# A selective scan on VectorE: the order of products, scans and row sums within sixteen pieces is rewritten

## The diff under test

VectorE's inner loop is taken apart into functions (`scan`, `beside`), and from the second run of each image on their calls stand in a written order of 16 pieces. The same instructions run with the same waits; TensorE's, ScalarE's and GpSimd's orders are untouched. The first run keeps the old order.

```diff
@@ -1455,39 +1455,60 @@
                     dve.wait_ge(b_full.sem, b_full.at(b, t + 1))
                     v.tensor_tensor(vk, ring(G, t), vk, ALU.mult).then_inc(v_ready.sem, 1)
 
+                def scan(t):
+
+                    r, n = divmod(t, NSTATE)
+                    q, i = divmod(r, 3)
+                    gk, ak, vk = ring(G, t), ring(A, t), two_banks(V_BANK[t % 2])
+                    dve.wait_ge(v_ready.sem, v_ready.at(b, t + 1))
+                    dve.wait_ge(a_ready.sem, a_ready.at(b, t + 1))
+                    if i > 0:
+                        dve.wait_ge(*saved(b, t - NSTATE))
+                    hk, dk, wk = (gk[:, ::-1], ak[:, ::-1], vk[:, ::-1]) if q % 2 else (gk, ak, vk)
+                    v.tensor_tensor_scan(hk, dk, wk, CARRY[:, n:n + 1] if i > 0 else 0.0, ALU.mult, ALU.add)\
+                        .then_inc(scanned.sem, 1)
+
+                def beside(t):
+
+                    r, n = divmod(t, NSTATE)
+                    if n == Y_AT and r >= 1 and not joined(r - 1):
+                        y_run(r - 1)
+                    if n in BY_DVE:
+
+                        dve.wait_ge(scanned.sem, scanned.at(b, t + 1))
+                        dve.wait_ge(c_full.sem, c_full.at(b, by_dve(t) + 1))
+                        v.tensor_tensor(ring(A, t), ring(G, t), two_banks(C_BANK), ALU.mult).then_inc(ch_dve.sem, 1)
+                    if t == REST_AT:
+                        split_rest(2, XP_BANK[2])
+                    if t == REST_LO_AT:
+                        split_lo(2)
+                    if r + 1 < RUNS and n == slot(r, FIRST_LOG1P_AT, LOG1P_AT):
+                        log1p(r + 1)
+                    if r + 1 < RUNS and n == slot(r, FIRST_DLT_AT, DLT_AT):
+                        dlt(r + 1)
+                    if r + 1 < RUNS and n == slot(r, FIRST_CUMSUM_AT, CUMSUM_AT):
+                        cumsum(r + 1)
+
                 times_b(0)
-                for r in range(RUNS):
-                    q, i = divmod(r, 3)
-                    for n in range(NSTATE):
-                        t = r * NSTATE + n
-                        gk, ak, vk = ring(G, t), ring(A, t), two_banks(V_BANK[t % 2])
-
-                        dve.wait_ge(v_ready.sem, v_ready.at(b, t + 1))
-                        dve.wait_ge(a_ready.sem, a_ready.at(b, t + 1))
-                        if i > 0:
-                            dve.wait_ge(*saved(b, t - NSTATE))
-                        hk, dk, wk = (gk[:, ::-1], ak[:, ::-1], vk[:, ::-1]) if q % 2 else (gk, ak, vk)
-                        v.tensor_tensor_scan(hk, dk, wk, CARRY[:, n:n + 1] if i > 0 else 0.0, ALU.mult, ALU.add)\
-                            .then_inc(scanned.sem, 1)
-                        if t + 1 < PIECES:
-                            times_b(t + 1)
-                        if n == Y_AT and r >= 1 and not joined(r - 1):
-                            y_run(r - 1)
-                        if n in BY_DVE:
-
-                            dve.wait_ge(scanned.sem, scanned.at(b, t + 1))
-                            dve.wait_ge(c_full.sem, c_full.at(b, by_dve(t) + 1))
-                            v.tensor_tensor(ak, gk, two_banks(C_BANK), ALU.mult).then_inc(ch_dve.sem, 1)
-                        if t == REST_AT:
-                            split_rest(2, XP_BANK[2])
-                        if t == REST_LO_AT:
-                            split_lo(2)
-                        if r + 1 < RUNS and n == slot(r, FIRST_LOG1P_AT, LOG1P_AT):
-                            log1p(r + 1)
-                        if r + 1 < RUNS and n == slot(r, FIRST_DLT_AT, DLT_AT):
-                            dlt(r + 1)
-                        if r + 1 < RUNS and n == slot(r, FIRST_CUMSUM_AT, CUMSUM_AT):
-                            cumsum(r + 1)
+                for t in range(NSTATE):
+                    scan(t)
+                    times_b(t + 1)
+                    beside(t)
+                times_b(NSTATE + 1)
+                for r in range(1, RUNS):
+                    def pieces(*steps):
+                        for step, n in steps:
+                            if r * NSTATE + n < PIECES:
+                                step(r * NSTATE + n)
+
+                    pieces((scan, 0), (scan, 1), (times_b, 2), (times_b, 3), (scan, 2), (beside, 2),
+                           (scan, 3), (times_b, 4), (beside, 3), (scan, 4), (times_b, 5), (beside, 4),
+                           (scan, 5), (times_b, 6), (beside, 5), (scan, 6), (times_b, 7), (beside, 6), (times_b, 8),
+                           (scan, 7), (scan, 8), (times_b, 9), (beside, 8),
+                           (scan, 9), (times_b, 10), (beside, 9), (times_b, 11),
+                           (scan, 10), (scan, 11), (times_b, 12), (times_b, 13),
+                           (scan, 12), (scan, 13), (beside, 12), (times_b, 14), (beside, 13), (times_b, 15),
+                           (scan, 14), (scan, 15), (times_b, 16), (times_b, 17))
                 v.tensor_scalar(ZG[0:C, :], X1[:, :], small(MG + 1), small(RSTD + 1), ALU.subtract, ALU.mult)\
                     .then_inc(zg_ready.sem, 1)
                 y_run(RUNS - 1)
```

## The computation

```python
dA = dlt[..., None] * A_log[None, :, :, None, :]
phi = jnp.exp(-jnp.cumsum(dA, axis=3))
dbx = dlt[..., None] * jnp.swapaxes(b, 2, 3)[:, :, None] * xs[..., None]
h = phi * jnp.cumsum(dbx / (phi + 1e-12), axis=3)
y = jnp.einsum('bkdln,bknl->bkdl', h, c) + Ds[None, :, :, None]
```

## Where the time went without the edit

| | before |
|---|---|
| median of three runs | 5109.8 us |
| profiled execution, its own time | 5109.48 us |
| its span | 5107.7 us |
| busy over the span: VectorE / GpSimd / ScalarE / TensorE | 86% / 75% / 70% / 70% |
| in 53 us of the scan stage (821 to 874 us): VectorE / GpSimd / ScalarE / TensorE busy | 52.41 / 50.35 / 40.45 / 35.35 us |
| mean granted clock of TensorE there, and over the span | 0.97, 0.946 |
| one product with B (L1456), mean of 1152 | 941 ns |
| one scan (L1470), with carry / without | 1808 / 1748 ns |
| broadcast of one row (L1085, two matmuls), in the scan stage at 746 us | 0.50 us |
| four matmuls of `add_y` (L1112) at 757 us, where the clock was low | 2.93 us |
| idle of VectorE before products with B, waiting for GpSimd, whole span | 14.4 us |

### One profiled run, no edit

How to read it: one execution, slowest core, us unless ns; L and a number is a source line. 1 busy time by engine, 2 the same in 40 slices (tenths; PEclk the granted TensorE clock), 3 DMA queues, 4 the chain that set the end, 5 groups by cost and what they waited for, 6 DMA issues and landing times.

```text
span 5107.7 us, 52113 instructions
## 1 busy us (share of the span) xinstructions
PE 3592.4 (70%) x12336; PEld 1732.2 (34%) x12336; DVE 4413.8 (86%) x3921; ACT 3594.4 (70%) x4620; POOL 3827.0 (75%) x2252
## 2 busy tenths in 40 slices
PE   7766666669776666666887666666688766666668
PEld 5322222224532222222453222222245322222224
DVE  5699999995569999999556999999955699999995
ACT  5688888872568888886256888878625688887862
POOL 3399999991339999999133999999813499999980
PEclk9899999999889999999988999999998899999999
DMA  0222222220022222222002222222100222222210
GB/s 27 57 72 81 72 81 75 76 67 9 8 58 74 78 74 81 72 80 64 10 8 58 75 81 74 78 73 82 60 11 6 61 75 78 75 81 73 80 59 7
DMA packets 121678, 307.63 MB, mean 60 GB/s; under 512 B 24644, under 2 KB 25412, under 8 KB 120356
## 3 DMA queue, kind: packets, MB, share of 16 engines
q1 hardware_dynamic: 120900, 300.45, 19.4%
q10 hardware_dynamic: 448, 3.54, 0.2%
HBM read 290.92 MB, written 5.90 MB: 58 GB/s over the span
## 4 chain that ended last, share of the span: by engine, by line
issue 31%; DVE 24%; PE 22%; ACT 16%; POOL 5%; DVEq 1%; ACTq 1%; DMA 0%; POOLq 0%; SPq 0%
DVE work L1470 10%; PE psum L884 8%; DVE psum L1456 7%; ACT work L765 5%; ACT work L751 5%; PE psum L1112 3%; POOL work L518 3%; PE psum L1158 2%; PE psum L956 2%; POOL work L533 2%; ACT L751 2%; PE psum L1085 2%; DVE work L1345 1%; ACT small L763 1%; PE psum L940 1%
## 5 line engine op out<-in xcount | busy, mean ns | idle before, releaser
L518 POOL TENSOR_TENSOR work<-work 128x768 f32<-128x768 f32 x1152 | 2077.3, 1819 | 35.2 <-ACT work L765 35.2
L1112 PE MATMUL psum<-work,packed_weights 128*128 128x512 f32 (+1 forms) x4608 | 1786.6, 512 | 106.9 <-DVE work L1414 26.2
L1085 PE MATMUL psum<-b_c_split_rows,state_selectors 96*128 96x512 bf16 x3168 | 809.8, 341 | 1208.8 <-DVE work L1470 1122.3
L533 POOL TENSOR_TENSOR work<-work,c_rows_spread 128x768 f32<-128x768 f32 x720 | 1317.5, 1830 | 172.9 <-DVE work L1470 172.9
L751 ACT ACTIVATE work<-work,neg_a 128x768 f32<-128x768 f32 x1152 | 1010.1, 926 | 607.4 <-PE psum L1112 590.8
L1470 DVE TENSOR_TENSOR_SCAN work<-work,small,psum 128x768 f32<-128x768 f32 x768 | 1388.9, 1808 | 42.5
L765 ACT ACTIVATE work<-work,small,neg_a 128x768 f32<-128x768 f32 x1152 | 1147.9, 1023 | 24.2
L1112 PEld LDWEIGHTS psum<-work,packed_weights 128*128 128x128 f32 x4608 | 827.0, 200 | 867.8 <-issue 617.5
L1456 DVE TENSOR_TENSOR psum<-work,psum 128x768 f32<-128x768 f32 x1152 | 1083.7, 941 | 14.4 <-POOL work L518 14.4
L1085 PEld LDWEIGHTS psum<-b_c_split_rows,state_selectors 96*128 96x128 bf16 x3168 | 201.2, 99 | 1792.5 <-DVE work L1470 1563.2
L1470 DVE TENSOR_TENSOR_SCAN work<-work,psum 128x768 f32<-128x768 f32 x384 | 671.2, 1748 | 5.9
(11 more groups left out here) (177 smaller groups left out, 3700.3 us busy)
## 6 DMA issues: line engine op xcount, KB each, us to landing
c_rows_spread<-c_rows SPq DMA_DIRECT2D x1440, 192.0 KB, 3.3
scan_input<-in_x SPq DMA_DIRECT2D x4, 864.0 KB, 6.3
b_c_split_rows<-work SPq DMA_DIRECT2D x24, 144.0 KB, 2.8
out<-work ACTq DMA_DIRECT2D x4, 864.0 KB, 4.8
b_c_split_rows<-work SPq DMA_DIRECT2D x24, 96.0 KB, 2.2
c_rows<-dt_and_c_rows SPq DMA_DIRECT2D x4, 384.0 KB, 3.6
packed_weights<-in_pack SPq DMA_DIRECT2D x1, 1188.0 KB
b_c_split_rows<-work SPq DMA_DIRECT2D x24, 48.0 KB, 1.9
```

Source lines behind the costliest of these rows:

```text
L518: nc.gpsimd.tensor_tensor(ring(G, t), ring(G, t), u(UX[r % 2], PC), ALU.mult)\
L533: nc.gpsimd.tensor_tensor(ring(A, t), ring(G, t), CR[:, k * PC:(k + 1) * PC], ALU.mult)\
L1085: last = mm(PS[:, bank + c0 // 512, 0:cw], spread, PBC[:, 2 * which + s, at + c0:at + c0 + cw], start=True, stop=True)
L1112: last = mm(PS[:, Y_BANK + c0 // 512, 0:cw], ident, ring(A, t)[:, c0:c0 + cw], start=(n == 0 and not (r >= 1 and joined(r - 1))), stop=(n ...
```

## Timing with the edit

Run time stayed within half a per cent, up by 0.17%.

After the change the kernel takes 5120.7 us (median of 12 runs, 5105.8 to 5132.0), before it 5113.9 us (12 runs, 5109.1 to 5114.7): a ratio of 1.0017, interval 1.0009 to 1.0025. The profiled execution took 5123.7 us, its span is 5121.8 us.

A forecast was written before the change was run, and what follows sets the result against it. VectorE was taken to set the pace of the scan stage. 82 us saved on its dependent scans, less 20 us lost to GpSimd and nothing for the second broadcast, gave 5045 us, range 5018 to 5085.

The forecast's parts named there:

- The dependence between a product and its scan: VectorE's scans directly behind the product they read: moving seven pieces a run saves 0.20 us each carried, 0.11 otherwise, 82 us.
- All of it on the path that sets the end: The 82 us saved on VectorE's path shorten the kernel fully as long as VectorE stays the slowest engine.
- The broadcast for the second product "just fits": TensorE's second broadcast of a pair, behind four matmuls of 1.46 us, is ready after 2.46 us; VectorE asks at 2.58.
- The way to a slower kernel named in the prediction: TensorE's clock low in a third of 204 pairs, stalls some 1.6 us each: 109 us against 82, 5137 us; slower 0.05.
- 20 us lost to GpSimd: Products with B that now come earlier (8, 13, 17) lean on GpSimd, near its pace in some runs: 20 us lost.

## Looking back

### Why the prediction was wrong

The forecast was 5045 us (5018 to 5085). Measured were 5120.7 us after the change and 5113.9 us before it.

**The main cause.** The new order took 85 us from VectorE's scans, as forecast, and lost them again because it made TensorE's clock fall. It puts two scans in a row and behind them two products with B, of which the second needs a broadcast that TensorE can make only after the second scan. VectorE has done its products first; TensorE meanwhile has nothing to do (2.20 us in the median at scans 14 and 15, 0.94 us at scans 10 and 11). At these two places the granted clock was at 1.2 instead of 2.4 GHz for a part or all of the following work in 86 of 132 pairs, mostly falling just after that work began. The row sum of four matmuls that stands between the two broadcasts of the pair then took 1.73 to 2.77 us instead of 1.46, and every one of these second products waited; with two more at the ends of first runs there are 88 waits of 1.07 us on average, 94 us. With TensorE's idle time filled by seven short matmul calls a run whose result nobody reads, and no other change, the clock of the scan stage went from 0.91 to 0.97, the waits for TensorE fell from 84.4 to 0.8 us by the profile's account, and the kernel took 5038.6 us instead of 5120.7. The same matmuls in the order of before changed nothing (0.9998 of before).

**The dependence between a product and its scan (0.20 us with a carry, 0.11 us without, in all 82 us): right.** The idle time in front of scans and their busy time fell by 85 us together.

**"All of it on the path that sets the end": right.** In the filled kernel VectorE's busy time fell by 42.1 us against before, its idle time in front of scans by 46.7 us and in front of products with C by 12.3 us, and its idle time in front of products with B rose by 32.8 us. That is 68.3 us less, and the span of the profiled execution fell by 68.3 us (by the medians the kernel gained 73 us). The 12.3 us of products with C are a gain that the forecast did not have.

**The broadcast for the second product "just fits" (2.46 us from the first scan's end, against 2.58 until VectorE asks for it): this is the step that failed.** It put the loss at nothing, and it was 94 us. At full clock the step holds: none of 46 such products waited. But the times of the matmuls were taken from the order of before, at a clock of 0.97 in the scan stage, as if the order of VectorE could not change the clock. After the change the clock there was 0.91, and a margin of 0.12 us is none when four matmuls can take up to 1.31 us longer.

**The way to a slower kernel named in the prediction (low clock in a third of 204 pairs, 1.6 us each, 109 us, 5137 us): this is what happened, and it was given a chance of 0.05.** Measured: 88 of 204 pairs, 1.07 us each, 94 us. The mechanism was right. That the sum came near is in part luck: more pairs stalled, each for less, because the clock was often low for only a part of the row sum. The prediction gives no reason for the low chance; the idle time in front of each pair could have been worked out from the new order.

**20 us lost to GpSimd: right.** VectorE's waits for GpSimd in front of products with B rose from 14.4 to 45.4 us by the page. Of these, 9.5 us belong to second products that started 0.11 us after their broadcast ended, so to TensorE; the other 21.5 us of the rise stand at piece 8 (15.0 us) and piece 3 (6.5 us). In the filled kernel the waits are 45.0 us, of which 24.0 at piece 8. GpSimd did not turn the result: with half of five of its ten products with C a run left out, the kernel took 5093.0 us, 28 us less, and GpSimd's own waits for scans went from 160.5 to 364.8 us.

**A repair that failed.** Giving both broadcasts of a pair before the two row sums took the waits at the two places from 94 to 13 us and made the kernel slower, 5267.6 us: the clock fell to 0.859 over the span, and the next broadcast came behind eight matmuls of 5.15 us. Moving the late broadcast moves the stall as long as the clock is low.

**Left open.** That filling the idle time keeps the clock up is shown; how long an idle time TensorE bears is not. At scans 0 and 1 of the changed kernel it had 1.49 us and never met a low clock; at scans 10 and 11 it had 0.94 us and often did; at scans 14 and 15 of the filled kernel 0.90 us were left and it never did. What TensorE does in the microseconds before differs between the places, and no run varied that alone.

### What to carry to other kernels

When instructions of one engine are put back to back, write down what the engine that feeds them does meanwhile: work that came evenly comes in bursts with a hole in front, and TensorE may run the burst at half its clock. Check a tight fit between two engines at both levels of the clock, not at the one of the old trace. If the hole can't be avoided, a few matmuls without a reader in it cost nothing while TensorE waits anyway: here they turned 1.0017 into 0.9854.

### What the runs showed of the hardware

An instruction of VectorE that does not depend on the one before it started 0.09 us before that one's end in these traces (a product of 0.94 us, the next start after 0.85); a scan that reads the product before it started 0.03 us after that one's end without a carry and 0.12 us after it with one. The order alone was worth 85 us on 476 scans. The Trainium skill ("VectorE: DVE Perf Modes", section "The DRAIN you can't avoid") says that the next operation does not start until the pipe is empty, and adds that one that is not held starts earlier. The trace agrees with the addition: the independent instruction started before its neighbour's end.

TensorE's clock fell to 1.2 GHz in 86 of 132 bursts behind idle times of 0.94 and 2.20 us (medians), in an engine that was busy 65% of the scan stage before the change and 69% after it. The Trainium skill ("TensorE: Matmul & The Clock Gate", section "A second HAM failure mode: psum-queue depth-cycling") tells of another kernel in which short idle times between groups of matmuls let the clock swing between its two levels. The trace agrees that short idle times can go with such a swing: the granted clock of the scan stage was 0.97 with the even order and 0.91 with the pairs.

The changed kernel's runs spread over 26 us, those of before over 6 and of the filled one over 4. The quickest (5105.8 us) had the highest mean clock, 0.911, but the mean clock does not order the rest: 5113.2 and 5132.0 us both had 0.906.
